# Loading one row block of a weight matrix in one transfer instead of two

### What is the reference?

```python
def layer(x, W, Wr, A, B, bias, lang):          # x: 1024 tokens x 512
    base = x @ W.T + bias
    top, sel = top_k(x @ Wr.T + lang, 2)         # 8 experts; lang only in the first layer
    gates = scatter(softmax(top), sel)           # tokens x 8
    h = einsum('td,erd->ter', x, A)              # rank 16
    return base + 2.0 * einsum('ter,te,eor->to', h, gates, B)

out = x + layer2(layer1(x))
```

### What does the change do?

Row block 1 is loaded by one transfer of 1032 columns (516 KB). Before, it came by two of 648 and 384 columns. The two casts and the two subtractions keep their columns, and both parts wait for the one transfer. Five `s1` transfers are issued in place of six.

```diff
-S1_LOADS = [(0, 0, RA + P), (0, RA + P, RA + S1W), (1, 0, RA + 2 * P), (1, RA + 2 * P, RA + S1W)]
-S1_LOADS += [(k, 0, RA + S1W) for k in range(2, KC)]
+S1_LOADS = [(0, 0, RA + P), (0, RA + P, RA + S1W)] + [(k, 0, RA + S1W) for k in range(1, KC)]
 S1_CASTS = [(0, 0, 0, RA), (1, 0, RA + P, RA + 3 * P), (1, 0, RA + 3 * P, RA + S1W)]
-S1_CASTS += [(n, k, a, b) for n, (k, a, b) in enumerate(S1_LOADS) if k]
+S1_CASTS += [(2, 1, 0, RA + 2 * P), (2, 1, RA + 2 * P, RA + S1W)] + [(k + 1, k, 0, RA + S1W) for k in range(2, KC)]
```

### What did one profiled run look like?

One profiled execution on the slowest core, in us unless ns is written; L12 is line 12 of the kernel. 1 busy time (PEld: TensorE's weight loads), 2 busy tenths in 40 slices (PEclk: granted clock), 3 DMA queues, 4 the chain that ended last, 5 costly groups with the idle time before them and its releaser, 6 DMA issues.

```text
span 71.9 us, 1122 instructions
## 1 busy us (share of the span) xinstructions
PE 68.2 (95%) x399; PEld 59.3 (83%) x399; DVE 51.1 (71%) x127; ACT 32.8 (46%) x59; POOL 10.9 (15%) x15
## 2 busy tenths in 40 slices
PE   5989999999999999999999999999999999999950
PEld 2268999999999999999888878977888888888940
DVE  0070779479999999999999864695979342089920
ACT  5254675589989992694545035030033170000050
POOL 4000000000000000000000029950000599200000
PEclk9999999999999999999999999999999999999999
DMA  0999999970000000000000000000000000009875
GB/s 8 301 267 392 399 400 425 433 302 23 0 0 0 0 5 0 0 0 9 0 0 0 0 0 0 0 5 0 0 0 0 0 9 0 0 0 374 324 290 180
DMA packets 3173, 7.45 MB, mean 104 GB/s; under 512 B 608, under 2 KB 992, under 8 KB 2912
## 3 DMA queue, kind: packets, MB, share of 16 engines
q1 hardware_dynamic: 3168, 7.38, 27.4%
HBM read 5.28 MB, written 2.10 MB: 103 GB/s over the span
## 4 chain that ended last, share of the span: by engine, by line
PE 91%; DMA 4%; ACT 1%; issue 0%
PE ps L507 25%; PE ps L509 24%; PE ps L508 24%; PE ps L625 5%; PE ps L629 4%; PE ps L628 4%; DMA s<-in_s 4%; PE ps L595 2%; PE ps L605 2%; ACT s_h L256 1%; PE ps L607 1%; ACT xt L316 1%
## 5 line engine op out<-in xcount | busy, mean ns | idle before, releaser
L196 POOL TENSOR_TENSOR xt<-xt,s 128x512 f32<-128x512 f32 x8 | 10.1, 1291 | 50.1 <-DVE gated L406 50.1
L331 DVE TENSOR_TENSOR s_l<-s,s_h 128x1024 fp32r<-128x1024 f32 (+5 forms) x11 | 10.0, 932 | 3.1 <-ACT s_h L256 3.0
L252 ACT COPY s<-ps 128x512 f32<-128x512 f32 x8 | 4.7, 587 | 15.0 <-PE ps L509 15.0
L507 PE MATMUL ps<-cw,xt_h 128*128 128x272 f32 x32 | 9.3, 289 | 0.0
L508 PE MATMUL ps<-cw,xt_h 128*128 128x272 f32 x32 | 9.2, 288 | 0.0
L509 PE MATMUL ps<-cw,xt_l 128*128 128x272 f32 x32 | 9.2, 287 | 0.0
L421 DVE SCALAR_TENSOR_TENSOR xt<-ps,bias,xt 128x512 f32<-128x512 f32 x7 | 5.0, 748 | 3.4 <-PE ps L509 3.4
L256 ACT CAST s_h<-s 128x256 fp32r<-128x256 f32 (+4 forms) x7 | 4.5, 668 | 4.0 <-DMA s<-in_s 3.9
L508 PEld LDWEIGHTS ps<-cw,xt_h 128*128 128x128 f32 x32 | 6.0, 189 | 0.0
L507 PEld LDWEIGHTS ps<-cw,xt_h 128*128 128x128 f32 x32 | 6.0, 188 | 0.0
L509 PEld LDWEIGHTS ps<-cw,xt_l 128*128 128x128 f32 x32 | 6.0, 188 | 0.0
(11 more groups left out here) (121 smaller groups left out, 170.6 us busy)
## 6 DMA issues: line engine op xcount, KB each, us to landing
xt<-in_xt SPq DMA_DIRECT2D x2, 1024.0 KB, 9.5
out<-xt SPq DMA_DIRECT2D x7, 256.0 KB, 2.0
s<-in_s SPq DMA_DIRECT2D x2, 516.0 KB, 6.0
m2b<-in_m2b SPq DMA_DIRECT2D x1, 512.0 KB, 7.2
s<-in_s SPq DMA_DIRECT2D x1, 324.0 KB, 4.7
m<-in_m SPq DMA_DIRECT2D x1, 272.0 KB, 7.4
s<-in_s SPq DMA_DIRECT2D x1, 260.0 KB, 2.7
s<-in_s SPq DMA_DIRECT2D x1, 256.0 KB, 2.8
```

Of the source, the lines that this page charges most:

```text
L196: nc.gpsimd.tensor_tensor(result[:, h, j, :], result[:, h, j, :], terms[:, n, :], ALU.add).then_inc(x_plus, 1)
L252: nc.scalar.copy(terms[:, n, :], ps[:, bank, :]).then_inc(term_out, 1)
L331: return nc.vector.tensor_tensor(out, whole, hi.bitcast(f32), ALU.subtract)
L507: nc.tensor.matmul(out, lhs[0], rhs[0], start=start, stop=False, skip_group_check=again)
```

### What were the times without the change?

| | us |
|---|---|
| median of 3 executions (73.45 to 75.78) | 73.62 |
| the profiled execution's own time | 73.65 |
| its span in the trace | 71.9 |
| TensorE busy in the span | 68.2 (95%) |
| ScalarE's cast of row block 1, first and second part | 0.732, 0.508 |
| VectorE's subtraction of row block 1, first and second part | 0.832, 0.551 |
| start to start of TensorE's matmuls of the first stage (6.72 to 6.90) | 0.18 |

### What did the forecast say?

TensorE was taken to bound the kernel nearly from end to end. Between a gain of 0.25 us and a loss of 0.5, most likely close to nothing, plus 0.1: 73.7 us, range 73.35 to 74.2.

### Did it help?

Run time went up by 1.2%.

The changed kernel took 74.72 us (median of 6, 74.28 to 75.32). Its ratio to the kernel before is 1.0123, interval 1.0082 to 1.0164: slower, by less than 2%. Executions well above their kernel's fastest are left out of the ratios, among them three of the six of the kernel before (median over all six 75.13 us, 73.45 to 76.0) and the three longest of the ten of the repeat. That repeat, beside 31 executions of the kernel before, gave 1.0062 (1.0017 to 1.0107); the medians over all of its executions, 74.50 and 73.84 us, are 0.9% apart.

A forecast was written before the change was run, and what follows sets the result against it.

The forecast's parts named there:

- TensorE bounds the rest, so a delay there is lost in full: After row block 1 starts: TensorE has hardly a gap later, so first-cast delay beyond 6.37 us is lost in full.
- the landing: Row block 1's merged transfer: lands at 6.1 to 6.6 us if longer rows lift the rate from 245 GB/s.
- the prediction's bad case: Row block 1 lands whole when the second part did, near 6.9; first cast 0.5 us later, time 74.1 us.
- later transfers are not what TensorE waits for: Loads after row block 1: one issue of about 0.45 us goes, but TensorE does not wait for these transfers.
- the slack of the gate: TensorE's wait for row block 1's first cast: matmuls could run from 7.08, not 7.16; at most 0.25 us to win.

### Why was the prediction wrong?

The prediction was 73.7 us, within 73.35 to 74.2, with the likeliest change close to nothing. The changed kernel took 74.72 us, 1.23% more than the kernel before (0.82 to 1.64%), and 0.62% more in a repeat (0.17 to 1.07%), where its median was 74.50 us, also outside.

**The main cause.** TensorE's first matmuls on row block 1 wait for ScalarE's first cast, and that cast now waits for one transfer that lands at 7.05 us. Before, it started at 6.37 on the first part alone. In the two traces the cast starts 0.70 us later (7.07), the matmuls start 0.70 later (7.86 against 7.16), row block 2 starts 0.70 later (10.70 against 10.00), and the span grows from 71.9 to 72.5 us. TensorE stands idle for 0.47 us before row block 1 in this trace; the trace of the repeat, its longest execution, has 1.41, and that of the one transfer with the token ids issued behind it 0.47.

**What held: TensorE bounds the rest, so a delay there is lost in full.** From the first matmul of row block 2 to the end every trace in which row block 2 itself arrived in time took the same:

| kernel | row block 2 starts, us | span | rest |
|---|---|---|---|
| before | 10.00 | 71.9 | 61.9 |
| before, repeated | 10.43 | 72.3 | 61.9 |
| two transfers, first cast waits for both | 10.32 | 72.2 | 61.9 |
| changed | 10.70 | 72.5 | 61.8 |
| changed, repeated | 11.55 | 73.4 | 61.9 |
| one transfer, token ids issued behind it | 10.69 | 72.5 | 61.8 |
| two transfers of 64 partitions | 11.39 | 73.3 | 61.9 |

**The step that failed: the landing.** The prediction put the landing of the whole row block at 6.1 to 6.6 us as the likely case, on the reading that rows of 1032 columns stream at 414 GB/s between 8 and 9 us and would lift the 245 GB/s of the stretch from 4 to 5 us. They did not. The changed kernel's loads moved 268 GB/s from 4 to 5 us and 268 from 5 to 6 us, where the kernel before moved 245 and 360; over the first 6 us it was 195 against 207. A rate from the steady stream was carried into the first microseconds, where the same rows do not reach it. Nor is the landing read off a mean rate. The trace holds 16 increments of a transfer's semaphore, and the cast waits for the sixteenth (three traces in each row):

| row block 1 | 8 of 16 in, us | all 16, us |
|---|---|---|
| second column part: before, before repeated, first cast waits for both | 5.85, 5.55, 5.47 | 6.92, 6.51, 6.61 |
| one transfer: changed, token ids issued behind it, no wait for it | 5.49, 5.52, 5.66 | 7.05, 7.04, 8.08 |

Half of the increments of the one transfer came about as early as half of the second part's; the last came later in all three traces. The landing came at 7.05, behind even the 6.9 of the prediction's bad case, in which the whole lands when the second part did. That bad case, a loss of 0.5 us, was the mechanism that acted; it was held for the edge of the range, and the measured losses, 0.62 and 1.23% of 73.6 us or 0.46 and 0.91 us, lie at it or beyond it.

**How the loss divides.** In the two traces about 0.6 of the 0.70 us is the wait for the second part's bytes (landings of 6.35 and 6.92 in the kernel before), and about 0.1 is the later landing of the whole (7.05). The times of the other runs do not show this split. With the two transfers kept and only the coarser wait added, the time rose by 0.28% (-0.17 to 0.73%). With the one transfer and no wait for it at all (row block 1's values left out), it rose by 0.46% (0.13 to 0.80%), and in the trace of its longest execution TensorE waited for row block 2 instead, which landed at 9.36 us. The prediction said that later transfers are not what TensorE waits for; this run shows that they can be. In the changed kernel's traces row block 2 arrived in time, so this loss does not add to the 0.70 us.

**A second thing missed: the slack of the gate changes from one execution to the next.** The prediction took from one trace that TensorE can start row block 1 at 7.08 us. In a second trace of the same kernel the first five matmuls took 2.02 us in place of 1.37, and TensorE came to row block 1 at 7.75, long after the first cast had its data (5.97). There the old kernel waits for nothing, and a cast 0.5 us later would cost less. With the coarser wait alone the cast started at 6.70 and cost 0.13 us, since the first five matmuls took 1.79 us. What differs is where the trace's record of TensorE's granted clock begins: at 3.68 us in the first trace, at 5.83 in the second and at 5.30 with the coarser wait, each at 1.00. The matmuls are slow until then. The two traces compared above are alike in it (3.68 and 3.85 us). This also widens the times: ten executions of the unchanged kernel lay between 73.45 and 74.37 us, and the range was drawn around three.

**What stays open: why the last increments come later with one transfer.** Issuing row blocks 2 and 3 as late as before, behind the one transfer, left its landing at 7.04 us in the trace (the changed kernel: 7.05), with a ratio of 1.0029 (0.9990 to 1.0069) that decides nothing. Two transfers of whole rows, 64 partitions each, landed later still (cast at 7.77, ratio 1.0150, interval 1.0097 to 1.0203), so two issues are not what made the old landing early. But those halves moved only 169 GB/s from 6 to 7 us, where every other trace moved 347 or more. Long rows fit both, but were not tried without a second difference. The Trainium skill says in "DMA: Bandwidth & Descriptors", section "Why a DMA increments its semaphore by 16 and not by 1", that one transfer runs on up to 16 engines that finish independently, and counts as landed with the last of them. The traces agree in this: when row block 1 had landed, at 7.05 us, the loads had moved about 1.57 MB (195 GB/s over 6 us, then 384 for 1.05 us), while row blocks 0 and 1 together hold 1.06 MB. The first increment of row block 2's semaphore came at 6.72 us, before the last of row block 1's. So other engines were well into the next loads; which engine was last was not seen.

### What carries over to other kernels?

Where the busiest engine waits for the first part of a load, merging that part with the rest moves the wait to the last byte, here from 6.35 to 7.05 us, so it is worth trying to leave it a transfer of its own. In this kernel the landing of the merged transfer was better read from the landing of its last part (6.92 us), plus something, than from the rate at which the same rows stream later. Before a wait of 0.1 to 0.5 us is priced from one trace, a second trace of the same kernel shows whether the waiting engine always gets there at the same time; here it came to row block 1 between 7.08 and 7.75 us.

### What did the runs show of the hardware?

The 16 semaphore increments of one transfer came far apart at the start of the kernel: those of the merged 516 KB transfer between 5.05 and 7.05 us, half of them by 5.49. In the longest execution of the changed kernel 14 had come by 6.23 us and the last came at 7.90. A wait for the whole transfer is a wait for the last of them.

The rate over the first 6 us says less: 195, 190 and 204 GB/s with one transfer of whole rows, 180 with two half transfers of whole rows, and 207, 218 and 206 with two column parts. This is no law, since the longest execution of the changed kernel moved 208 and yet landed row block 1 at 7.90 us.

TensorE's first five float32 matmuls took 1.37, 1.79 and 2.02 us in three traces with the same loads.
